# Layer-norm statistics by accumulator outputs and ScalarE squares in an attention and mixture-of-experts layer on eight cores

## The chip, the cores and the metric

One Trainium2 chip, all 8 cores, each with its own share of the data and no exchange between them. The metric is the device time of the slowest core, in microseconds. TensorE multiplies matrices, VectorE and ScalarE work element by element, GpSimd (POOL) casts and issues DMAs, SyncE (SP) issues DMAs. Each engine runs its own instructions in the order of the program and waits for the others on semaphores.

## The reference

The input x has 16 sequences of 4096 tokens of width 1024; each core takes two. The layer is single-head causal attention, a residual addition and a layer norm, then a mixture of 32 experts (hidden width 128, the 4 best of 32 by a router) with a shared expert of width 512, again a residual addition and a layer norm. Cut to what matters:

```python
def _layernorm(x, axis=-1, eps=1e-5):
    m = jnp.mean(x, axis=axis, keepdims=True)
    v = jnp.var(x, axis=axis, keepdims=True)
    return (x - m) / jnp.sqrt(v + eps)

x = _layernorm(x + attention(x, WQ, WK, WV))      # causal softmax(q k^T / 32) v
x = _layernorm(x + ffn(x, router_w, gate_w, up_w, down_w, sgate_w, sup_w, sdown_w))
```

The norm is over the 1024 features of one token. The change concerns the two norms.

## The kernel before

Each core works on its two sequences (batches b = 0 and 1) one after the other, and then on the feed-forward part of both together. Operations are recorded in program order by `B.op(engine, function, reads, writes)`, which keeps for each buffer who wrote and who read it, and puts semaphore waits in front of an operation for what it depends on. One `B.op` can hold several instructions; others wait for its last one. Each engine then runs its own list strictly in that order.

**Attention, per batch.** K^T and V of the batch are computed first into SBUF (L306 to L340). Then a loop over 32 tiles T of 128 query tokens (L642) does, in this program order: every fourth tile, `emit_Q(g)`, the Q projection of four tiles (TensorE L403, evacuated by ScalarE L409, through PSUM banks 0 and 1); `emit_S(T)`, the scores of tile T; `emit_C(T)`, its softmax correction; and `make_TA(T-1)`, the attention output and the norm of the tile before.

`emit_S(T)` goes over the visible keys in chunks of 1024 columns: TensorE L436 writes a pair of PSUM banks (0 and 1, then 2 and 3, in turn), VectorE adds the mask to the last block (L444), takes the maximum (L450) and negates it (L455), ScalarE takes the exponential with its sum as an accumulator output (L461). A third chunk reuses the first one's banks and waits for its exponential. T below 8 has one chunk, T from 8 two, from 16 three, from 24 four. `emit_C(T)` makes the common maximum and the rescaling of the chunks on VectorE (L473 to L495).

`make_TA(T)` first flushes what was left of the tile before that: the cast of the normalised tile to bf16 on POOL (L612), 8 transposes on TensorE into the PSUM tile p7 (L618), the copy out on VectorE (L623), the store (L625). Then the probabilities are transposed, 8 blocks at a time, into p6 and p7 in turn (L523), copied by ScalarE (L533), and multiplied with V into banks 4 and 5 (L546, L550). The second group of transposes needs p7, and so waits for L623. Behind the last multiplication comes the norm: `res_add` on VectorE (L567 and L571: PSUM times the reciprocal softmax sum plus the residual, into x1tF), `bn_stats` on the two halves (L587, L588), `bn_aggr` (L590, mean and variance), eps added (L592), ScalarE Ln and Exp with scale -0.5 (L595, L598), VectorE subtracts the mean and multiplies (L601), SP stores the tile (L606).

On VectorE the norm of tile T-1 so stands behind `emit_C(T)` and ahead of the maxima of `emit_S(T+1)`. On ScalarE, L595 and L598 stand ahead of the evacuations of `emit_Q` and of the exponentials of `emit_S(T+1)`.

**Feed-forward.** A router (L714 to L779), then for each of 32 experts and 4 shared slices the gate and up matmuls (L825 to L839) with Silu on ScalarE (L846, L847).

**Down projection.** A loop over 64 tiles of 128 tokens: TensorE makes 72 matmuls of 512 columns into banks 0 and 1 or 2 and 3, by tile in turn (L969 to L978); VectorE adds the residual (`res2`, L986, L988), `bn_stats` (L993, L994), `bn_aggr` (L996), eps (L998), ScalarE Ln and Exp (L1001, L1004), VectorE normalises (L1007), SP stores (L1011).

## Time and profile before

| | us |
|---|---|
| median of 3 runs | 6330.45 |
| the three runs | 5781.43, 6330.45, 6476.28 |
| the profiled execution | 5774.57 |
| its span on the slowest core (core 6) | 5773.0 |
| spans of the eight cores | 5724.4 to 5773.0 |
| TensorE busy | 4874.5 (84% of the span) |
| VectorE busy | 1753.8 (30%) |
| ScalarE busy | 758.6 (13%) |
| GpSimd busy | 408.4 (7%) |

The profile is of one execution, on its slowest core. Busy times overlap between engines. Matmuls are pipelined, so that one is on record for longer than the distance to the next. The idle time of an engine before an instruction is put down to what released it; where several were waited for, to the one that came last.

### The profile page before, as it was taken

To read this page: it belongs to the slowest core of one execution; us is meant where nothing else is said; L and a number is where in the kernel's file an instruction comes from. 1 tells how busy PE (TensorE), PEld (TensorE's weight loads), DVE (VectorE), ACT (ScalarE), POOL (GpSimd) and SP (SyncE) were. 2 spreads that over 40 slices of the span, in tenths; PEclk is the share of its full clock that TensorE was granted. 3 is DMA by queue.
4 is the path that set the end of the run, shared out by engine and by line. 5 is a ranking of instruction groups with operands and counts; after the bars stand their busy time and mean duration, and the time that the engine had idled before them with its cause. 6 is when DMAs were issued, how large, how long until landed. Compare 5 with 4: busy or idle time off the path is not lost.

```text
span 5773.0 us, 62594 instructions; the slowest of 8 cores (5724.4 to 5773.0 us)
## 1 busy us (share of the span) xinstructions
PE 4874.5 (84%) x23456; PEld 2236.3 (39%) x23456; DVE 1753.8 (30%) x3048; ACT 758.6 (13%) x1507; POOL 408.4 (7%) x549
## 2 busy tenths in 40 slices
PE   6957777758767777734999999999999989999999
PEld 2423333323333333322444444444444434444444
DVE  2323332223233323225333333233333312222222
ACT  0012222210022222201111111111111110000000
POOL 0000000000000000000111111011111100000000
PEclk9978999989988999966999999999999999999999
DMA  4142221023232110041555555456665534444543
GB/s 67 28 100 62 54 54 34 31 56 52 44 88 70 52 44 30 28 140 48 134 133 135 132 135 118 95 133 137 135 132 138 135 86 141 154 131 144 159 132 102
DMA packets 368727, 551.60 MB, mean 96 GB/s; under 512 B 228784, under 2 KB 261808, under 8 KB 364464
## 3 DMA queue, kind: packets, MB, share of 16 engines
q0 software_dynamic: 241296, 303.17, 25.9%
q1 hardware_dynamic: 127136, 244.43, 12.8%
q8 instruction: 194, 3.18, 0.2%
q14 instruction: 101, 0.83, 0.1%
HBM read 480.53 MB, written 160.43 MB: 111 GB/s over the span
## 4 chain that ended last, share of the span: by engine, by line
PE 76%; DVE 9%; DMA 6%; issue 4%; ACT 3%; DVEq 0%; POOL 0%; ACTq 0%; SPq 0%; POOLq 0%
PE pp L825 8%; PE pp L827 8%; PE pp L839 8%; PE pp L837 8%; PE pp L969 8%; PE pp L971 8%; PE pp L546 5%; PE pp L550 5%; PE pp L436 4%; PE pp L403 3%; DMA arena<-gw 2%; DMA arena<-xT 2%; PE pp L306 2%; PE pp L308 2%; PE pp L333 2%
## 5 line engine op out<-in xcount | busy, mean ns | idle before, releaser
L825 PE MATMUL pp<-arena 128*128 128x512 bf16 x2304 | 882.2, 383 | 34.1 <-DMA arena<-gw 33.8
L827 PE MATMUL pp<-arena 128*128 128x512 bf16 x2304 | 881.4, 383 | 0.0
L837 PE MATMUL pp<-arena 128*128 128x512 bf16 x2304 | 873.2, 379 | 0.0
L839 PE MATMUL pp<-arena 128*128 128x512 bf16 x2304 | 873.2, 379 | 0.0
L969 PE MATMUL pp<-arena 128*128 128x512 bf16 x2048 | 777.1, 379 | 34.2 <-DMA arena<-sas 34.2
L971 PE MATMUL pp<-arena 128*128 128x512 bf16 x2048 | 776.9, 379 | 0.0
L546 PE MATMUL pp<-arena 128*128 128x512 bf16 x1056 | 462.2, 438 | 121.1 <-ACT arena L533 114.2
L436 PE MATMUL pp<-arena 128*128 128x512 bf16 (+3 forms) x2304 | 477.3, 365 | 52.7 <-ACT arena L461 33.3
L864 DVE TENSOR_TENSOR arena<-arena,pp 128x512 f32<-128x512 f32 x256 | 176.1, 688 | 1125.7 <-PE pp L839 1125.7
L550 PE MATMUL pp<-arena 128*128 128x512 bf16 x1056 | 456.6, 432 | 0.0
L846 ACT ACTIVATE arena<-pp 128x512 f32<-128x512 f32 x288 | 172.0, 597 | 1719.4 <-PE pp L827 1719.4
L825 PEld LDWEIGHTS pp<-arena 128*128 128x128 bf16 x2304 | 227.2, 99 | 317.5 <-issue 52.3
L436 PEld LDWEIGHTS pp<-arena 128*128 128x128 bf16 x2304 | 219.8, 99 | 311.2 <-issue 83.8
L827 PEld LDWEIGHTS pp<-arena 128*128 128x128 bf16 x2304 | 227.0, 99 | 274.9 <-issue 9.0
L839 PEld LDWEIGHTS pp<-arena 128*128 128x128 bf16 x2304 | 225.5, 98 | 271.8
L837 PEld LDWEIGHTS pp<-arena 128*128 128x128 bf16 x2304 | 225.5, 98 | 271.8
L869 DVE TENSOR_TENSOR arena<-arena 128x1024 bf16<-128x1024 f32 x256 | 313.7, 1225 | 53.0 <-DVE arena L866 53.0
L969 PEld LDWEIGHTS pp<-arena 128*128 128x128 bf16 x2048 | 200.6, 98 | 276.9 <-issue 35.8
L523 PE MATMUL p<-idb,arena 128*128 128x128 bf16 x1056 | 105.5, 252 | 238.2 <-DVE arena L623 238.2
L403 PE MATMUL pp<-arena 128*128 128x512 bf16 x1024 | 231.0, 384 | 80.4 <-DMA arena<-xT 60.5
L971 PEld LDWEIGHTS pp<-arena 128*128 128x128 bf16 x2048 | 200.5, 98 | 242.0 <-issue 0.8
L306 PE MATMUL pp<-arena 128*128 128x512 bf16 x512 | 196.5, 384 | 111.4 <-DMA arena<-xT 102.2
(100 smaller groups left out, 3959.9 us busy)
## 6 DMA issues: line engine op xcount, KB each, us to landing
arena<-ws POOLq DMA_DIRECT2D x256, 512.0 KB, 5.3
hps<-arena SPq DMA_DIRECT2D x128, 512.0 KB, 2.7
arena<-hps POOLq DMA_DIRECT2D x16, 4096.0 KB, 22.2
arena<-xT POOLq DMA_DIRECT2D x32, 1024.0 KB, 10.8
arena<-x SPq DMA_DIRECT2D x64, 512.0 KB, 4.2
x1s<-arena SPq DMA_DIRECT2D x64, 512.0 KB, 2.9
arena<-x1s SPq DMA_DIRECT2D x64, 512.0 KB, 5.2
y<-arena SPq DMA_DIRECT2D x64, 512.0 KB, 3.3
```

Source lines behind the costliest of these rows:

```text
L306: inst = e.matmul(p[bA][:, :], st, xtq_sl(s0, k, 0, 512), start=(k == 0), stop=(k == KD - 1))
L403: inst = e.matmul(p[bk][:, :], st, xtqBs[sl][:, k * 512:(k + 1) * 512], start=(k == 0), stop=(k == KD - 1))
L436: inst = e.matmul(ppair[pr][:, 512 * sbi: 512 * sbi + wseg], st, a1[:, k * S + 1024 * c + 512 * sbi: k * S + 1024 * c + 512 * sbi + wseg], ...
L546: inst = e.matmul(p[4][:, :], st, a1[:, VB + tt * 1024: VB + tt * 1024 + 512], start=fi, stop=la)
L550: inst = e.matmul(p[5][:, :], st, a1[:, VB + tt * 1024 + 512: VB + (tt + 1) * 1024], start=fi, stop=la)
L825: inst = e.matmul(p[0][:, :], st, x1tr_sl(h, k, n0l, n0l + 512), start=(k == 0), stop=(k == KD - 1))
L827: inst = e.matmul(p[1][:, :], st, x1tr_sl(h, k, n0l + 512, n0l + 1024), start=(k == 0), stop=(k == KD - 1))
L837: inst = e.matmul(p[2][:, :], st, x1tr_sl(h, k, n0l, n0l + 512), start=(k == 0), stop=(k == KD - 1))
L839: inst = e.matmul(p[3][:, :], st, x1tr_sl(h, k, n0l + 512, n0l + 1024), start=(k == 0), stop=(k == KD - 1))
L869: B.op("dve", lambda e, hb=hb, pos=pos, ws_=wslot: e.tensor_tensor(out=hb[:, pos * 1024:(pos + 1) * 1024], in0=t1[:, :], in1=wful[ws_][:, ...
L969: inst = e.matmul(p[b0][:, :], st, a1[:, c * D: c * D + 512], start=(c == 0), stop=False)
L971: inst = e.matmul(p[b1][:, :], st, a1[:, c * D + 512: (c + 1) * D], start=(c == 0), stop=False)
```

## The change

Both norms get their statistics in another way. In the attention norm, `res_add` gives an accumulator output for each half (sx2, the sums of the 512 elements). The two `bn_stats` and the `bn_aggr` are gone. ScalarE squares the two halves of x1tF with accumulator outputs (sq2); the squares themselves go to PSUM banks 4 and 5, where nobody reads them. VectorE makes the mean (reduce_sum of sx2, times 1/D) and its square, then the sum of sq2, times 1/D minus the squared mean, and adds eps. Ln, Exp and the normalisation stay, the latter with the new mean.

```diff
                     e.scalar_tensor_tensor(
                         out=x1tF[:, 0:512], in0=p[4][:, :],
                         scalar=linv[:, q:q + 1],
-                        in1=xres[q][:, 0:512], op0=ALU.mult, op1=ALU.add)
+                        in1=xres[q][:, 0:512], op0=ALU.mult, op1=ALU.add,
+                        accum_out=sx2[:, 0:1])
...
-                def bns1(e):
-                    e.bn_stats(bnb[:, 0:6], x1tF[:, 0:512])
-                    return e.bn_stats(bnb[:, 6:12], x1tF[:, 512:1024])
-                B.op("dve", bns1, reads=[x1fB], writes=[bnbB])
-                B.op("dve", lambda e: e.bn_aggr(bna[:, :], bnb[:, :]),
-                     reads=[bnbB], writes=[bnaB])
+                def sqp(e):
+                    e.activation(out=p[4][:, :], in_=x1tF[:, 0:512],
+                                 func=AF.Square, accum_out=sq2[:, 0:1])
+                    return e.activation(out=p[5][:, :], in_=x1tF[:, 512:1024],
+                                        func=AF.Square, accum_out=sq2[:, 1:2])
+                B.op("act", sqp, reads=[x1fB], writes=[sq2B, pB[4], pB[5]])
+                B.op("dve", lambda e: e.reduce_sum(
+                    mn1[:, :], sx2[:, :], axis=AX.X), reads=[sx2B], writes=[mn1B])
                 B.op("dve", lambda e: e.tensor_scalar(
-                    out=rstd[:, :], in0=bna[:, 1:2], scalar1=EPS, scalar2=None,
-                    op0=ALU.add), reads=[bnaB], writes=[rstdB])
+                    out=mn1[:, :], in0=mn1[:, :], scalar1=1.0 / D, scalar2=None,
+                    op0=ALU.mult), reads=[mn1B], writes=[mn1B])
+                B.op("dve", lambda e: e.tensor_tensor(
+                    out=m2t[:, :], in0=mn1[:, :], in1=mn1[:, :], op=ALU.mult),
+                    reads=[mn1B], writes=[m2tB])
+                B.op("dve", lambda e: e.reduce_sum(
+                    rstd[:, :], sq2[:, :], axis=AX.X), reads=[sq2B], writes=[rstdB])
+                B.op("dve", lambda e: e.scalar_tensor_tensor(
+                    out=rstd[:, :], in0=rstd[:, :], scalar=1.0 / D,
+                    in1=m2t[:, :], op0=ALU.mult, op1=ALU.subtract),
+                    reads=[m2tB], writes=[rstdB])
+                B.op("dve", lambda e: e.tensor_scalar(
+                    out=rstd[:, :], in0=rstd[:, :], scalar1=EPS, scalar2=None,
+                    op0=ALU.add), reads=[rstdB], writes=[rstdB])
...
-                    out=x1tF[:, :], in0=x1tF[:, :], scalar1=bna[:, 0:1],
+                    out=x1tF[:, :], in0=x1tF[:, :], scalar1=mn1[:, :],
```

The norm of the down projection is changed in the same way, with t2 in place of x1tF. Its residual addition, a `tensor_tensor` before, becomes a `scalar_tensor_tensor` with the scalar 1.0 and an accumulator output, and the squares go to the tile's own two banks:

```diff
-                e.tensor_tensor(out=t2[:, 0:512], in0=p[b0][:, :],
-                                in1=xrC[s][:, 0:512], op=ALU.add)
+                e.scalar_tensor_tensor(
+                    out=t2[:, 0:512], in0=p[b0][:, :], scalar=1.0,
+                    in1=xrC[s][:, 0:512], op0=ALU.mult, op1=ALU.add,
+                    accum_out=sx2[:, 0:1])
...
+            def sqp2(e, b0=b0, b1=b1):
+                e.activation(out=p[b0][:, :], in_=t2[:, 0:512],
+                             func=AF.Square, accum_out=sq2[:, 0:1])
+                return e.activation(out=p[b1][:, :], in_=t2[:, 512:1024],
+                                    func=AF.Square, accum_out=sq2[:, 1:2])
+            B.op("act", sqp2, reads=[t2B], writes=[sq2B2, pB[b0], pB[b1]])
```

## Rows read from the trace of the kernel before

**Rows 1.** The header of the page.
```profile
span 5773.0 us, 62594 instructions; the slowest of 8 cores (5724.4 to 5773.0 us)
```

**Rows 2.** Stretches: length, busy us of PE, PEld, DVE, ACT, POOL, clock, DMA.
```profile
284.00:1286.00 1002.00, 698.09 (x3504) 328.00 (x3504) 294.23 (x648) 206.06 (x393) 42.77 (x45) 0.88 0.22 55
...
4735.00:5773.00 1038.00, 996.13 (x4608) 451.12 (x4608) 241.07 (x450) 27.26 (x129) 39.79 (x33) 0.98 0.45 140
```

**Rows 3.** Waits of TensorE: waiter <- releaser: us in total, times, longest.
```profile
PE p L523 <- DVE arena L623: 238.2, 48, 6.5
...
PE p L618 <- POOL arena L612: 54.3, 16, 7.0
...
PE pp L436 <- ACT arena L461: 33.3, 24, 1.9
PE pp L403 <- ACT arena L409: 19.9, 15, 1.5
...
PE p L618 <- DVE nmx L455: 15.1, 4, 4.3
...
PE p L618 <- DVE mxs L450: 6.8, 2, 3.4
PE p L618 <- DVE pp L444: 5.1, 2, 2.5
```

**Rows 4.** Timeline of a late attention tile: start, length, engine, line [idle before <-releaser].
```profile
2366.62 0.74 DVE L571 SCALAR_TENSOR_TENSOR arena<-pp,linv,arena 128x512 f32<-128x512 f32 x1
2367.47 0.70 DVE L587 BATCH_NORM_STATS2 bnb<-arena 128x6 f32<-128x512 f32 x1
...
2369.17 0.15 DVE L592 TENSOR_SCALAR rstd<-bna 128x1 f32<-128x1 f32 x1
2369.42 0.20 ACT L595 ACTIVATE rstd<-rstd 128x1 f32<-128x1 f32 x1 [5.81 <-DVE rstd L592]
...
2370.03 0.81 DVE L601 TENSOR_SCALAR arena<-arena,bna,rstd 128x1024 f32<-128x1024 f32 x1 [0.70 <-ACT rstd L598]
...
2372.33 1.11 ACT L461 ACTIVATE arena<-pp,nmx 128x1024 bf16<-128x1024 f32 x1 [2.41 <-DVE nmx L455]
...
2373.34 0.19 ACT L461 ACTIVATION_READ_ACCUMULATOR arena<-pp,nmx 128x1 f32 x1
...
2373.89 6.21 PE L436 MATMUL pp<-arena 128*128 128x512 bf16 x32 [1.34 <-ACT arena L461]
...
2387.27 1.01 PE L523 MATMUL p<-idb,arena 128*128 128x128 bf16 x8 [6.27 <-DVE arena L623]
```

**Rows 5.** Timeline beside S(15) of batch 0, the mask on VectorE.
```profile
602.09 0.30 DVE L444 TENSOR_TENSOR pp<-pp,cmf 128x128 f32<-128x128 f32 x1 [0.42 <-PE pp L436]
```

**Rows 6.** Groups by line and shape: count, busy us, mean ns, idle before.
```profile
L846 ACT ACTIVATE arena<-pp 128x512 f32<-128x512 f32 x288 | 172.0, 597 | 1719.4 <-PE pp L827 1719.4
...
L461 ACT ACTIVATE arena<-pp,nmx 128x512 bf16<-128x512 f32 x8 | 5.5, 688 | 9.8 <-DVE gm L473 5.2 <-DVE nmx L455 4.6
```

**Rows 7.** Timeline, two small dependent operations of VectorE.
```profile
2061.26 0.16 DVE L483 TENSOR_TENSOR al<-al,sums 128x3 f32<-128x3 f32 x1 [1.05 <-ACT al L479]
2061.53 0.16 DVE L487 TENSOR_REDUCE lv<-al 128x1 f32<-128x3 f32 x1
```

**Rows 8.** Groups by line: ScalarE's table loads, first and last of three.
```profile
L409 ACT ACT_TABLE_LOAD x1 | 1.3, 1283 | 317.9 <-PE pp L403 317.9
...
L1001 ACT ACT_TABLE_LOAD x1 | 1.3, 1283 | 58.1 <-DVE rstd L998 58.1
```

**Rows 9.** Stretches behind a wait of TensorE, as in rows 2.
```profile
2387.30:2391.30 4.00, 4.00 (x16) 1.99 (x17) 0.00 (x0) 0.00 (x0) 0.00 (x0) 0.50 0.29 66
1725.20:1726.80 1.60, 1.05 (x16) 0.91 (x16) 0.77 (x5) 1.25 (x3) 0.00 (x0) 1.00 1.01 259
```

**Rows 10.** Timeline, eight transposes each behind a wait of TensorE.
```profile
1680.08 1.01 PE L618 MATMUL p<-idb,arena 128*128 128x128 bf16 x8 [3.40 <-DVE mxs L450]
...
1725.29 0.61 PE L618 MATMUL p<-idb,arena 128*128 128x128 bf16 x8 [2.53 <-DVE pp L444]
```

More of the change, by code:

```diff
@@ L202, in build_program @@
     bna = sb("bna", (128, 2), F32)
+    sx2 = sb("sx2", (128, 2), F32)
+    sq2 = sb("sq2", (128, 2), F32)
+    mn1 = sb("mn1", (128, 1), F32)
+    m2t = sb("m2t", (128, 1), F32)
     rstd = sb("rstd", (128, 1), F32)
@@ L573, in res_add @@
                         scalar=linv[:, q:q + 1],
-                        in1=xres[q][:, 512:1024], op0=ALU.mult, op1=ALU.add)
+                        in1=xres[q][:, 512:1024], op0=ALU.mult, op1=ALU.add,
+                        accum_out=sx2[:, 1:2])
                 B.op("dve", res_add, reads=[pB[4], pB[5], linvB[q], xresB[q]],
-                     writes=[x1fB])
+                     writes=[x1fB, sx2B])
                 if DBG:
@@ L601, in emit @@
                 B.op("dve", lambda e: e.tensor_scalar(
-                    out=x1tF[:, :], in0=x1tF[:, :], scalar1=bna[:, 0:1],
+                    out=x1tF[:, :], in0=x1tF[:, :], scalar1=mn1[:, :],
                     scalar2=rstd[:, :], op0=ALU.subtract, op1=ALU.mult),
-                    reads=[bnaB, rstdB], writes=[x1fB])
+                    reads=[mn1B, rstdB], writes=[x1fB])
                 n0 = (b * TPB + T) * 128
@@ L985, in res2 @@
             def res2(e, b0=b0, b1=b1, s=nt % 2):
-                e.tensor_tensor(out=t2[:, 0:512], in0=p[b0][:, :],
-                                in1=xrC[s][:, 0:512], op=ALU.add)
-                return e.tensor_tensor(out=t2[:, 512:1024], in0=p[b1][:, :],
-                                       in1=xrC[s][:, 512:1024], op=ALU.add)
-            B.op("dve", res2, reads=[pB[b0], pB[b1], xrCB[nt % 2]], writes=[t2B])
-            def bns2(e):
-                e.bn_stats(bnb[:, 0:6], t2[:, 0:512])
-                return e.bn_stats(bnb[:, 6:12], t2[:, 512:1024])
@@ L995, in build_program @@
-            B.op("dve", bns2, reads=[t2B], writes=[bnbB2])
-            B.op("dve", lambda e: e.bn_aggr(bna[:, :], bnb[:, :]),
-                 reads=[bnbB2], writes=[bnaB2])
-            B.op("dve", lambda e: e.tensor_scalar(
-                out=rstd[:, :], in0=bna[:, 1:2], scalar1=EPS, scalar2=None,
-                op0=ALU.add), reads=[bnaB2], writes=[rstdB2])
+                e.scalar_tensor_tensor(
+                    out=t2[:, 0:512], in0=p[b0][:, :], scalar=1.0,
+                    in1=xrC[s][:, 0:512], op0=ALU.mult, op1=ALU.add,
+                    accum_out=sx2[:, 0:1])
@@ new lines, in res2 @@
+                return e.scalar_tensor_tensor(
+                    out=t2[:, 512:1024], in0=p[b1][:, :], scalar=1.0,
+                    in1=xrC[s][:, 512:1024], op0=ALU.mult, op1=ALU.add,
+                    accum_out=sx2[:, 1:2])
+            B.op("dve", res2, reads=[pB[b0], pB[b1], xrCB[nt % 2]],
+                 writes=[t2B, sx2B2])
+            def sqp2(e, b0=b0, b1=b1):
[3 more added lines that the diff above has]
+                                    func=AF.Square, accum_out=sq2[:, 1:2])
@@ new lines, in build_program @@
+            B.op("act", sqp2, reads=[t2B], writes=[sq2B2, pB[b0], pB[b1]])
+            B.op("dve", lambda e: e.reduce_sum(
+                mn1[:, :], sx2[:, :], axis=AX.X), reads=[sx2B2], writes=[mn1B2])
+            B.op("dve", lambda e: e.tensor_scalar(
+                out=mn1[:, :], in0=mn1[:, :], scalar1=1.0 / D, scalar2=None,
+                op0=ALU.mult), reads=[mn1B2], writes=[mn1B2])
+            B.op("dve", lambda e: e.tensor_tensor(
+                out=m2t[:, :], in0=mn1[:, :], in1=mn1[:, :], op=ALU.mult),
+                reads=[mn1B2], writes=[m2tB2])
@@ new lines, in build_program @@
+            B.op("dve", lambda e: e.reduce_sum(
+                rstd[:, :], sq2[:, :], axis=AX.X), reads=[sq2B2], writes=[rstdB2])
+            B.op("dve", lambda e: e.scalar_tensor_tensor(
+                out=rstd[:, :], in0=rstd[:, :], scalar=1.0 / D,
+                in1=m2t[:, :], op0=ALU.mult, op1=ALU.subtract),
+                reads=[m2tB2], writes=[rstdB2])
+            B.op("dve", lambda e: e.tensor_scalar(
+                out=rstd[:, :], in0=rstd[:, :], scalar1=EPS, scalar2=None,
+                op0=ALU.add), reads=[rstdB2], writes=[rstdB2])
@@ L1007, in build_program @@
             B.op("dve", lambda e, s=nt % 2: e.tensor_scalar(
-                out=outb[s][:, :], in0=t2[:, :], scalar1=bna[:, 0:1],
+                out=outb[s][:, :], in0=t2[:, :], scalar1=mn1[:, :],
                 scalar2=rstd[:, :], op0=ALU.subtract, op1=ALU.mult),
-                reads=[t2B, bnaB2, rstdB2], writes=[outBB[nt % 2]])
+                reads=[t2B, mn1B2, rstdB2], writes=[outBB[nt % 2]])
             out_toks.append(B.op("sp", lambda e, s=nt % 2, nt=nt: e.dma_start(
```

2 lines of the change are left out of this document (added).

## The prediction

> **What bounds the kernel now.** I read the header of the page first, for the execution that the sum is made against: its span is 5773.0 us [rows 1]. It took 5774.57 us from outside, 1.6 us more than its span. The median of the three runs shown, 6330.45 us, lies 9.6% above it and the lowest, 5781.43 us, 0.1%; my forecast is for an execution like the profiled one.
>
> Then the busy times by stage [rows 2]. The change touches two stages. In an attention stage (batch 0 is shown, 284 to 1286 us; batch 1 runs the same code) TensorE works 698 of 1002 us, VectorE 294, ScalarE 206: no engine is full, so a chain of waits sets the time. In the last stage, the down projection, TensorE works 996 of 1038 us: it is the bound, and the normalisation there runs beside it.
>
> So the question is which TensorE waits in attention end with the normalisation. The view of waits for TensorE [rows 3] has these: 24 at L618 (the transposes of the previous normalised tile; rows of 16, 4, 2 and 2), 24 at L436 (third chunk of the scores, waits for the softmax exponential), and 15 at L403 (Q projection, waits for ScalarE's evacuation), 14 of them at the start of a group of four tiles other than the first (one is the first group's, before any normalisation). The 48 waits at L523 (238.2 us) are longer, but come after these in the same chain. 24 + 24 + 14 = 62. There are 64 normalisations in attention; the two left over are those that run beside S(15) of each batch.
>
> The timeline of a late tile [rows 4] shows the order. The last matmul of the attention output ends, VectorE adds (L567, L571), takes statistics (L587 to L592), ScalarE makes the reciprocal root (L595, L598), VectorE normalises (L601, start 2370.03), and only behind it, in order on VectorE, stands the maximum of the first score chunk, which the exponential L461 (2372.33) waits for, which TensorE's third chunk waits for: 1.34 us idle. From there TensorE's own scores run, then maxima, rescaling and the copy L623 follow, and L523 has waited 6.27 us. A delay of the normalisation goes through all of it one for one. In the first tile of a group it goes through ScalarE, in whose queue the evacuations L409 stand behind L595 and L598. In the short tiles (under 16) it goes by L601 to the POOL cast L612, which L618 waits for. Only beside S(15) is there room: VectorE there still waits 0.42 us for TensorE before the mask L444 [rows 5].
>
> **The change, per tile in attention.** Interval before, from the end of L571 (2366.62 + 0.74 = 2367.36) to the start of L601 (2370.03): 2.67 us [rows 4].
>
> Interval after, step by step:
> - The two accumulator outputs of L567 and L571. No row shows one on VectorE. On ScalarE the accumulator read of L461 starts 1.01 us into a 1.11 us instruction and lasts 0.19, so it lengthens it by 0.09 [rows 4]. I take 0.1 each, 0.2 together; bounds 0 and 0.38 (two whole reads of 0.19).
> - Handover VectorE to ScalarE: L592 starts 2369.17, lasts 0.15, L595 starts 2369.42: 0.10 [rows 4].
> - Two squares of 128x512 with accumulators. L846, a 512-wide float activation, takes 597 ns, L461 of that width, with a bias from memory, 688 [rows 6]. The square has no such bias: 0.60, plus 0.09 for the read, less what adjacent instructions overlap: 1.30 for the pair. Bounds: 1.1 (no read, some overlap) and 1.58 (2 x (0.69 + 0.10)). I take 1.30, since L846's form is the nearest. The source is SBUF and the target PSUM, which no row shows together.
> - Back to VectorE 0.10, then reduce_sum, the fused multiply and subtract, and the eps addition. Small dependent VectorE operations start 0.27 us apart (L483 to L487) [rows 7]: 2 x 0.27, and 0.25 from the last to ScalarE, as L592 to L595 has it.
> - L595 to L601 unchanged: 0.61.
>
> Sum: 0.20 + 0.10 + 1.30 + 0.10 + 0.54 + 0.25 + 0.61 = 3.10, so +0.43 us. By the low bounds 2.70 (+0.03), by the high ones 3.56 (+0.89). The removed statistics (1.70 us, L587 to L592) are work that VectorE no longer has, but it stands idle for the squares instead, because the reduce_sum of the squares waits for them in its queue ahead of L601 and of everything behind. The three new operations on the mean (3 x 0.27 = 0.8) fit into the 1.5 us of that idle time: nothing; without that cover they would cost 0.8 per tile.
>
> 62 x 0.43 = 27 us.
>
> **Edits costed at nothing.** ScalarE takes 1.3 us more per tile at 206 of 1002 us busy [rows 2]; what stands behind the squares in its queue (Ln, Exp, the evacuations, the next exponentials) stood behind Ln already and is delayed by the same 0.43, not by more. The squares overwrite banks 4 and 5 and free them later; the next attention output, which needs them, comes after the scores and the transposes. No DMA is added or moved; the store L606 and the residual load follow 0.43 later and have a whole tile. In the down projection a tile has 996 / 64 = 15.6 us of TensorE work and the two bank pairs alternate, so the whole chain of a tile (1.4 us of additions, 3.1 us as above, 0.8 us of normalising) stays beside it; only behind the last tile do they show, with +0.5 us. Cover gone, they would cost 64 x 0.5 = 32 us.
>
> Sum: 5774.6 + 27 + 0.5 = 5802 us, +0.5%.
>
> **The rivals.**
>
> Table loads. The page's groups hold three ACT_TABLE_LOADs in all, of 1283 ns each (first L409, last L1001) [rows 8]: one at the first Copy of attention, after which Copy, Exp and Ln run on without another for both batches, one for Silu, one for Ln again. Whether Square belongs with Copy, Exp and Ln no row tells. If it does not, each tile loads twice, before Square and before Ln, on the chain: 2 x 1.283 = 2.57 us. 62 x (0.43 + 2.57) + 3 (the last tile) = 189, which gives 5964 us (+3.3%). The waits at L436 would then be over 4 us, and TensorE's clock may fall there too (below), which gives up to 6040. This is the case on the other side of 2%. It decides from 115 us / 62 = 1.86 us per tile; one load per tile would be 62 x (0.43 + 1.28) = 106 us and stays under. For it: Silu did need a load. Against: three functions already share one, and a square is as plain as a copy. 13 in 100.
>
> On this the Trainium skill (ScalarE: Activation LUTs, Table sets: the hidden batching unit) says that functions come in sets, that cheap ones such as copy, relu, identity and abs are in each, and that exp and ln share one. This trace agrees for Copy, Exp and Ln with its one load. It does not name square among the cheap. It gives 2.66 us for a switch; with that the rival, as an estimate, would be 62 x (0.43 + 5.32) = 357 us, 6132 us; a load in this trace takes 1.283 us, and nothing beside it is on record.
>
> The clock. After the 6.27 us wait TensorE's granted clock is 0.50, its 1.2 GHz level, for the next 4 us [rows 9]: 2.0 us lost at each such fall. After a 2.53 us wait it is 1.00 (2.4 GHz), and eight transposes take 0.61 us; after one of 3.40 us they take 1.01 [rows 9, 10]. The waits at L436 and L403 grow from 1.34 and about 1.4 (19.9 over 14) to some 1.8, short of the 2.53 that left the clock full; only the two waits of 2.53 reach 3.0, between the two levels seen, 2 x 2.0 us at most. Should it fall at all the same, 24 + 14 of them cost 38 x 2.0 = 76 us: 5878 us (+1.8%). 5 in 100.
>
> A slow accumulating form. If VectorE's accumulating addition took twice its 0.74 us, that is 1.5 us more per tile, 62 x 1.93 = 120: 5895 us (+2.1%). Nothing in the trace speaks for it; L461's accumulate adds only its read. 3 in 100.
>
> The squares hidden. If they ran beside other VectorE work, the 1.70 us removed less 0.54 added would be a gain, -1.16 x 62 = -72: 5703 us (-1.3%). Against it: VectorE is in order and waits for their sum. With a case of no effect at all (5775), 5 in 100. Over 2% of gain would need more per tile than the statistics cost.
>
> **How the numbers follow.** The forecast has 74 in 100; its own range, from the bounds, is 62 x 0.03 to 62 x 0.89 and the tail: 5777 to 5830 us. The range of 8 in 10 reaches down for no effect with 0.2% of spread (5765) and up over the clock's case (5880); left out are the table loads, the slow form and most of the gain. About 2% is what a measurement of this kernel can tell from no change: slower by over 2% is 0.13 + 0.03 = 0.16, faster 0.02, within 0.82.
>
> **What would show it.** Right: still three table loads; in a late tile 3.1 us from the end of the second addition to the normalisation, with VectorE idle about 1.5 us of it for the squares; the wait at L436's third chunk 1.8 us instead of 1.34; the waits after it as before; the down projection stage as long as before. Wrong: a load before each Square (128 or more), another clock behind the grown waits, accumulating additions well over 0.74 us, or TensorE waiting in the down projection.

## Result, and the profile after

| | before | after |
|---|---|---|
| lowest of all | 5771.32 us | 5791.14 us |
| median of all | 5830.76 us (12 runs) | 5816.73 us (11 runs) |
| ratio | 1 | 1.0045, 95% interval 1.0026 to 1.0064 |
| forecast | | 5802 us, range 5765 to 5880 |

The changed kernel is 0.45% slower, 26 us, which is within 2%. Its median of 5816.73 us lies in the range. In some executions of either kernel the cores of one die run at a lower clock and the time is some per cent longer; the ratio leaves them out, but the medians above hold them and so stand the other way round, and so does the 6330.45 us ahead of the prediction, of which 5802 us would be 8% less, a gain that no run shows. The profiled execution of after took 5998.08 us; one of its cores:

```profile
core 1: 5789.1 us, clock 0.934
```

All rows of after below are of core 1, whose clock of 0.934 is near the 0.936 of the core shown of before.

The stretches first, with the columns of [rows 2]: the attention of batch 0, then the down projection.

```profile
284.00:1286.00 1002.00, 700.52 (x3504) 328.76 (x3504) 271.84 (x776) 248.61 (x521) 40.76 (x42) 0.88 0.21 54
4750.00:5789.00 1039.00, 997.28 (x4613) 451.44 (x4611) 197.10 (x706) 112.68 (x385) 39.72 (x33) 0.98 0.43 139
```

In attention VectorE has gone from 294 to 272 us and ScalarE from 206 to 249: the work did move. Still neither is full. In the down projection TensorE works 997 of 1039 us, as before.

The timeline of the same late tile as in [rows 4], from the additions to the third chunk's matmuls:

```profile
2382.15 0.75 DVE L572 SCALAR_TENSOR_TENSOR arena<-pp,linv,arena 128x512 f32<-128x512 f32 x1 [19.38 <-PE pp L555]
2382.82 0.08 DVE L572 DVE_READ_ACCUMULATOR arena<-pp,linv,arena 128x1 f32 x1
2382.82 0.75 DVE L577 SCALAR_TENSOR_TENSOR arena<-pp,linv,arena 128x512 f32<-128x512 f32 x1
2383.50 0.08 DVE L577 DVE_READ_ACCUMULATOR arena<-pp,linv,arena 128x1 f32 x1
...
2383.73 0.60 ACT L594 ACTIVATE pp<-arena 128x512 f32<-128x512 f32 x1 [3.93 <-DVE arena L577]
...
2384.20 0.16 DVE L604 TENSOR_TENSOR m2t<-mn 128x1 f32<-128x1 f32 x1
2384.26 0.19 ACT L594 ACTIVATION_READ_ACCUMULATOR pp<-arena 128x1 f32 x1
2384.36 0.58 ACT L596 ACTIVATE pp<-arena 128x512 f32<-128x512 f32 x1
2384.88 0.19 ACT L596 ACTIVATION_READ_ACCUMULATOR pp<-arena 128x1 f32 x1
2385.17 0.15 DVE L607 TENSOR_REDUCE rstd<-sq 128x1 f32<-128x2 f32 x1 [0.80 <-ACT pp L596]
2385.43 0.16 DVE L609 SCALAR_TENSOR_TENSOR rstd<-rstd,m2t 128x1 f32<-128x1 f32 x1
2385.70 0.15 DVE L613 TENSOR_SCALAR rstd<-rstd 128x1 f32<-128x1 f32 x1
2385.95 0.20 ACT L616 ACTIVATE rstd<-rstd 128x1 f32<-128x1 f32 x1 [0.88 <-DVE rstd L613]
...
2386.55 0.81 DVE L622 TENSOR_SCALAR arena<-arena,mn,rstd 128x1024 f32<-128x1024 f32 x1 [0.70 <-ACT rstd L619]
...
2390.41 6.21 PE L441 MATMUL pp<-arena 128*128 128x512 bf16 x32 [1.67 <-DVE mxs L455]
```

From the end of the second addition (2382.82 + 0.75 = 2383.57) to the normalisation (2386.55) it is 2.98 us, where it was 2.67. The squares and their reads run from 2383.73 to 2385.07. VectorE makes the mean beside them (L604 is the last of its three operations) and then stands idle 0.80 us for their sum. TensorE's wait at the third chunk of the scores has grown from 1.34 to 1.67 us. The view puts it down to VectorE's maximum, because that ended last before it; what the matmuls need is the exponential of the first chunk (L466, L461 before), whose read ends at 2390.05 (2389.86 + 0.19), and they start 0.36 us behind it, as they do in [rows 4] (2373.53 and 2373.89).

The waits of TensorE, as in [rows 3]:

```profile
PE p L528 <- DVE arena L644: 236.1, 48, 6.5
PE p L639 <- POOL arena L633: 58.2, 16, 7.2
PE pp L441 <- DVE mxs L455: 36.8, 22, 1.7
...
PE pp L408 <- ACT arena L414: 24.5, 15, 1.8
...
PE p L639 <- DVE nmx L460: 13.3, 3, 4.6
...
PE p L639 <- DVE mxs L455: 11.7, 3, 4.1
...
PE p L639 <- DVE pp L449: 6.0, 2, 3.1
...
PE pp L441 <- DVE nmx L460: 3.8, 2, 1.9
```

The same waits in the same places. The 24 at L639 (before L618) have grown from 81.3 to 89.2 us together, the 24 at L441 (before L436) from 33.3 to 40.6, the 15 at L408 (before L403) from 19.9 to 24.5: 19.8 us in all. L528 (before L523) has still 48 of 5 us each.

The table loads, from the groups by line:

```profile
L414 ACT ACT_TABLE_LOAD x1 | 1.3, 1283 | 315.9 <-PE pp L408 315.9
L867 ACT ACT_TABLE_LOAD x1 | 1.3, 1283 | 8.1 <-PE pp L848 8.1
L1042 ACT ACT_TABLE_LOAD x1 | 1.3, 1283 | 0.9 <-DVE rstd L1039 0.9
```

There are three, as before: Square has none, neither between Copy and Ln in attention nor behind Silu, where the load stands at L1042, the first Ln of the down projection.

### The profile page after: what moved, and what is told of

Read it like the earlier page. It is cut to its first block, busy times and chain, and to the rows that moved or that the text cites. A ratio compares the mean times of both kernels' runs of the same rounds, so it can differ in the third digit from the quotient of the medians.

```text
span 5996.5 us, 64193 instructions; the slowest of 8 cores (5774.7 to 5996.5 us)
## 1 busy us (share of the span) xinstructions
PE 5088.5 (85%) x23456; PEld 2287.5 (38%) x23456; DVE 1665.1 (28%) x3560; ACT 929.1 (15%) x2019; POOL 407.4 (7%) x549
## 4 chain that ended last, share of the span: by engine, by line
PE 78%; DVE 7%; DMA 6%; ACT 4%; issue 4%; DVEq 0%; POOL 0%; ACTq 0%; SPq 0%; POOLq 0%
PE pp L991 9%; PE pp L993 9%; PE pp L846 8%; PE pp L848 8%; PE pp L860 8%; PE pp L858 8%; PE pp L441 5%; PE pp L551 5%; PE pp L555 5%; PE pp L408 3%; DMA arena<-xT 2%; PE pp L310 2%; PE pp L312 2%; DMA arena<-gw 2%; PE pp L337 2%
## 5 line engine op out<-in xcount | busy, mean ns | idle before, releaser
L441 PE MATMUL pp<-arena 128*128 128x512 bf16 (+3 forms) x2304 | 476.7, 364 | 60.5 <-DVE mxs L455 36.8
L991 PEld LDWEIGHTS pp<-arena 128*128 128x128 bf16 x2048 | 221.7, 108 | 345.3 <-issue 331.1
L846 PEld LDWEIGHTS pp<-arena 128*128 128x128 bf16 x2304 | 227.4, 99 | 313.3 <-issue 47.5
L441 PEld LDWEIGHTS pp<-arena 128*128 128x128 bf16 x2304 | 219.5, 98 | 318.3 <-issue 91.7
L993 PEld LDWEIGHTS pp<-arena 128*128 128x128 bf16 x2048 | 221.7, 108 | 311.1 <-issue 296.8
L848 PEld LDWEIGHTS pp<-arena 128*128 128x128 bf16 x2304 | 227.2, 99 | 275.9 <-issue 10.5
L858 PEld LDWEIGHTS pp<-arena 128*128 128x128 bf16 x2304 | 225.4, 98 | 271.8
L860 PEld LDWEIGHTS pp<-arena 128*128 128x128 bf16 x2304 | 225.5, 98 | 271.8
L528 PE MATMUL p<-idb,arena 128*128 128x128 bf16 x1056 | 106.0, 253 | 236.1 <-DVE arena L644 236.1
L408 PE MATMUL pp<-arena 128*128 128x512 bf16 x1024 | 231.4, 385 | 84.4 <-DMA arena<-xT 59.9
L1008 DVE SCALAR_TENSOR_TENSOR arena<-pp,arena 128x512 f32<-128x512 f32 x64 | 44.3, 692 | 901.6 <-PE pp L1000 859.5
```

The source lines that it names most:

```text
L408: inst = e.matmul(p[bk][:, :], st, xtqBs[sl][:, k * 512:(k + 1) * 512], start=(k == 0), stop=(k == KD - 1))
L441: inst = e.matmul(ppair[pr][:, 512 * sbi: 512 * sbi + wseg], st, a1[:, k * S + 1024 * c + 512 * sbi: k * S + 1024 * c + 512 * sbi + wseg], ...
L846: inst = e.matmul(p[0][:, :], st, x1tr_sl(h, k, n0l, n0l + 512), start=(k == 0), stop=(k == KD - 1))
L848: inst = e.matmul(p[1][:, :], st, x1tr_sl(h, k, n0l + 512, n0l + 1024), start=(k == 0), stop=(k == KD - 1))
L858: inst = e.matmul(p[2][:, :], st, x1tr_sl(h, k, n0l, n0l + 512), start=(k == 0), stop=(k == KD - 1))
L860: inst = e.matmul(p[3][:, :], st, x1tr_sl(h, k, n0l + 512, n0l + 1024), start=(k == 0), stop=(k == KD - 1))
```

## Experiments

Eight cores differ by some microseconds in where they wait, and only the attention stages can change much. So beside the ratio of times I use these readings of the records, taken on all eight cores and given as the median of them. **Stage** is the time from the first residual addition to the last normalisation of a batch, both batches together. **Interval** is that from the end of the second addition to the start of the normalisation. **Idle** is the part of a stage in which TensorE has no matmul on record, **busy** the rest. For the clock: **half** is the time in a stage in which the granted clock was at its 1.2 GHz level, in so many **stretches**. If the busy time inside such stretches is halved, 1215 to 1221 us of it are left in every kernel: the work is the same, and what busy has above 1221 is what the clock costs (134 us in before). Half of the half-rate time would be too much for that, since TensorE also waits in such stretches.

| kernel | ratio (95%) | interval | stage | idle | busy | half, in stretches |
|---|---|---|---|---|---|---|
| before | 1 | 2.66 | 1851.5 | 497 | 1355 | 379, 64 |
| after | 1.0045 (1.0026 to 1.0064) | 2.98 | 1877.8 | 513 | 1364 | 401, 64 |
| attention alone | 1.0025 (0.9994 to 1.0055) | 2.98 | 1875.3 | 513 | 1361 | 395, 63 |
| down projection alone | 0.9979 (0.9947 to 1.0010) | 2.66 | 1852.0 | 497 | 1356 | 379, 64 |
| more VectorE work | 1.0069 (1.0046 to 1.0091) | 2.98 | 1887.2 | 517 | 1370 | 416, 67 |
| squares twice | 1.0249 (1.0222 to 1.0275) | 4.19 | 1999.7 | 585 | 1415 | 546, 90 |
| first square early | 0.9929 (0.9889 to 0.9970) | 2.31 | 1821.9 | 475 | 1347 | 355, 61 |
| short chain | 0.9879 (0.9796 to 0.9962) | 1.67 | 1802.1 | 442 | 1360 | 375, 64 |
| norm moved | 0.9991 (0.9980 to 1.0003) | 9.37 | 1848.3 | 481 | 1367 | 465, 64 |
| moved, changed | 0.9994 (0.9981 to 1.0008) | 8.78 | 1848.9 | 479 | 1370 | 458, 63 |
| moved, short | 0.9913 (0.9892 to 0.9935) | 8.77 | 1805.8 | 450 | 1356 | 412, 64 |
| transposes late | (below) | 8.91 | 1757.3 | 419 | 1338 | 334, 63 |
| late, changed | 0.9833 (0.9811 to 0.9855) | 8.32 | 1754.8 | 420 | 1336 | 326, 59 |
| late, short | 0.9759 (0.9737 to 0.9781) | 8.32 | 1708.7 | 379 | 1329 | 282, 60 |

On two cores of after's profile, 4 and 5, the stage took 1940 us, on the other six 1875 to 1879; the median stands for the six.

The **theory**: the norm's statistics lie on a chain to TensorE's waits in attention, so that only their latency counts. The **rivals**: that the time comes from the down projection, from VectorE's load, or from the clock.

### The two halves of the change

The first kernel takes the change in attention and leaves the down projection as it was, the second the other way round.

> The changed norm in attention alone; the down projection as before. Chain theory (what counts is the time from the second residual addition to the normalisation, 2.67 us before and 2.98 with the change, passed on 62 times): 62 x 0.31 = +19 us, ratio 1.003. Rival, the cost sits in the down projection (its extra small operations): ratio 1.000 here. Rival, VectorE load (the 1.2 us per tile taken off VectorE pay): under 1.000.

> The changed norm in the down projection alone; attention as before. Chain theory: only the last tile shows, +0.3 to +0.5 us, ratio 1.000, and no new waits of TensorE in that stage. Rival, the cost sits in the down projection: +20 to +26 us, ratio 1.004.

Measured: the stage lengthens by 23.8 us with the change in attention alone (its cores 1872.1 to 1878.6, those of before 1849.9 to 1854.5, so they do not overlap) and by 0.5 with the other half. Of the 23.8 us, 16 are idle time of TensorE and 6 busy time, the clock's. The times agree, at 1.0025 and 0.9979, though both intervals reach 1 or pass it. With the change in the down projection alone, the waits of TensorE in that stage are one line:

```profile
PE pp L974 <- DMA arena<-sas: 33.3, 1, 33.3
```

It is the wait for the first data, which before has too. What follows: the cost is in attention, and the added work of the down projection, 64 tiles of it, is hidden behind TensorE.

### The same chain, longer

```diff
+                def sqp0(e):
+                    e.activation(out=p[4][:, :], in_=x1tF[:, 0:512],
+                                 func=AF.Square)
+                    return e.activation(out=p[5][:, :], in_=x1tF[:, 512:1024],
+                                        func=AF.Square)
+                B.op("act", sqp0, reads=[x1fB], writes=[pB[4], pB[5]])
```

> As the first kernel (changed norm in attention alone), with both squares made once more beforehand, without accumulator: about 1.25 us more on the same chain, nothing else. Chain theory: interval 4.2 us, 1.55 over before, 62 x 1.55 = +96 us, ratio 1.017, if the clock stays as it is; the wait of TensorE at the third score chunk grows from 1.34 to about 2.9 us, past the 2.5 us that left the clock full, and where it falls each costs up to 2 us more: up to +170 us, ratio 1.03. ScalarE load rival (ScalarE has 75% of its time free): about 1.003, as the first kernel.

Measured: 1.0249. Against before the interval has grown by 1.53 us and the stage by 148 us. One for one it would be 62 x 1.53 = 95. TensorE's idle time has grown by 88, so nearly all of the delay is passed on; its busy time has grown by 60 with the same work, which is the clock's part, with 90 half-rate stretches in place of 64. The rival of ScalarE's load (ratio about 1.003) falls. The timeline of a late tile and two stretches, ahead of a wait of TensorE and behind it, show where a new one comes from:

```profile
2508.37 7.90 PE L441 MATMUL pp<-arena 128*128 128x512 bf16 x32 [2.88 <-DVE nmx L460]
```

```profile
2499.70:2505.40 5.70, 5.70 (x27) 2.45 (x25) 2.46 (x10) 2.86 (x8) 0.00 (x0) 1.00 0.00 1
2508.40:2512.00 3.60, 3.60 (x10) 1.29 (x11) 0.00 (x0) 1.21 (x2) 0.00 (x0) 0.53 0.24 97
```

Ahead of the 2.88 us wait at the scores the granted clock was 1.00, behind it 0.53, and the 32 matmuls take 7.90 us, where after has 6.21. This is the rival of the clock, in a kernel whose waits are long enough for it. It does not come every time: over the eight cores, 153 of the 192 waits of about 3 us at the third chunk that had the full clock ahead of them have half-rate time in them or in the 3 us behind. In after the same wait is 1.67 us; of the 202 such waits of over 1.15 us at the scores (L441) 22 have it, in before 26 of 224, and the number of half-rate stretches is that of before.

### The same chain, shorter

The first kernel makes addition and square in halves, so that ScalarE squares the first half while VectorE adds the second. The second also folds the small operations: Square takes a scale of 1/32 (so that its sum is already divided by D), epsilon and one half's sum go into the mean's term beside the second square, and Ln takes that term as its bias.

```diff
+                B.op("act", lambda e: e.activation(
+                    out=rstd[:, :], in_=sq2[:, 1:2], func=AF.Ln,
+                    bias=m2t[:, :], scale=1.0),
+                    reads=[sq2cB, m2tB], writes=[rstdB])
```

> As the first kernel, but each half is an operation of its own, so that the square of half one runs on ScalarE beside the second residual addition; VectorE's work is the same as in the first kernel. Chain theory: of the two squares (1.3 us) only the second stays on the chain: interval about 2.30 us instead of 2.98, 0.37 less than before, 62 x -0.37 = -23 us, ratio 0.996. VectorE load rival: no difference from the first kernel, since the same instructions run.

> As the one before, and the small operations leave the chain: ScalarE squares x/32, VectorE makes the bias (eps minus the squared mean plus the mean square of half one) while the second square runs, and Ln takes that bias and the second accumulator itself. Chain theory: 0.1 + 0.7 + 0.1 + 0.6 = 1.5 to 1.6 us instead of 2.67, 62 x -1.1 = -68 us, ratio 0.988. Less gain than that if another chain takes over once TensorE no longer waits at the third score chunk (1.34 us) and the Q projection (1.4 us), which are all there is to win in 38 of the 62 tiles. VectorE load rival: VectorE has two small operations (0.5 us) fewer per tile than in the first kernel, 62 x -0.5 = -31 us against it at most, ratio about 0.998.

Measured: 0.9929 and 0.9879, with intervals of 2.31 and 1.67 us. Against attention alone the stage is 53 and 73 us shorter; TensorE's idle time has fallen by 38 and 71, where 62 times the shorter interval is 42 and 81. In the first kernel the clock gives another 13, in the second nothing. The rival of VectorE's load had no difference for the first kernel and at most 31 us for the second, and falls. The timeline of the second, one tile:

```profile
2391.53 0.75 DVE L582 SCALAR_TENSOR_TENSOR arena<-pp,linv,arena 128x512 f32<-128x512 f32 x1
2391.76 0.60 ACT L578 ACTIVATE pp<-arena 128x512 f32<-128x512 f32 x1 [4.13 <-DVE arena L572]
...
2393.25 0.29 ACT L612 ACTIVATE rstd<-sq,m2t 128x1 f32<-128x1 f32 x1
2393.95 0.81 DVE L622 TENSOR_SCALAR arena<-arena,mn,rstd 128x1024 f32<-128x1024 f32 x1 [0.79 <-ACT rstd L619]
2394.68 1.22 DVE L456 TENSOR_REDUCE mxs<-pp 128x1 f32<-128x1024 f32 x1
...
2396.25 1.11 ACT L467 ACTIVATE arena<-pp,nmx 128x1024 bf16<-128x1024 f32 x1 [2.41 <-DVE nmx L461]
2397.26 0.19 ACT L467 ACTIVATION_READ_ACCUMULATOR arena<-pp,nmx 128x1 f32 x1
...
2397.81 7.07 PE L442 MATMUL pp<-arena 128*128 128x512 bf16 x32 [0.38 <-ACT arena L467]
```

The square (L578) starts 0.23 us into the second addition (L582), and Ln (L612) reads the second square's sum itself, with no VectorE operation between. The waits of TensorE at the third chunk and the Q projection are now:

```profile
PE pp L442 <- ACT arena L467: 13.7, 26, 1.9
PE pp L409 <- ACT arena L415: 6.6, 14, 0.8
```

They are 0.5 us each, for 1.7 and 1.6 in after. In the tile shown the maximum still starts right behind the normalisation and the exponential behind that; its read ends at 2397.45, TensorE's own matmuls at 2397.43, and the next start 0.36 us behind, as before. So the chain through the norm is still the last one there, but only just: TensorE is ready when it ends, and a still shorter one could bring no more than these 0.4 us in such a tile. That is a part of why 71 us came and not 81. The latency of the chain, on ScalarE and VectorE together, sets the price in both directions; the change in itself (squares on ScalarE) is slower only in the form in which it waits for both additions and has three dependent operations behind.

### VectorE's load

One `bn_stats` over 512 elements, with a result that nobody reads, stands in the idle time that VectorE spends on the squares:

```diff
+                B.op("dve", lambda e: e.bn_stats(
+                    bnb[:, 0:6], x1tF[:, 0:512]), reads=[x1fB], writes=[bnbB])
                 B.op("dve", lambda e: e.reduce_sum(
```

> The first kernel (changed norm in attention alone) with one bn_stats of 512 elements (0.69 us), its result unused, put back on VectorE ahead of the sum of the squares, where VectorE waits for ScalarE. Chain theory: it lies in that idle time (about 1.6 us, of which 0.8 are filled), interval still 2.98, attention as long as in the first kernel, ratio 1.003. VectorE load rival: +0.69 us x 64 = +44 us on the first kernel, ratio 1.010.

```profile
2435.90 0.69 DVE L607 BATCH_NORM_STATS2 bnb<-arena 128x6 f32<-128x512 f32 x1
...
2437.87 0.81 DVE L624 TENSOR_SCALAR arena<-arena,mn,rstd 128x1024 f32<-128x1024 f32 x1 [0.70 <-ACT rstd L621]
```

Measured: 1.0069 (1.0046 to 1.0091), which is neither the 1.003 of the theory nor the 1.010 of the rival. The median interval is 2.98 us, that of after, with 0.69 us more of VectorE's work in each; in 72 of the 512 tiles of the eight cores it is longer (32 with attention alone), by 0.05 in the tile shown, where `bn_stats` ends at 2436.59, behind the squares. The stage is 12 us longer than with attention alone, 4 in idle time and 10 in busy time (the medians do not add up exactly); if VectorE's work had to be paid for, it would be 62 x 0.69 = 43. So most of the added work is hidden, and by the same measure the 1.70 us of statistics that the change takes off VectorE are worth little as a relief; that way round it was not tried. Most of the 12 us is the clock's: 67 half-rate stretches in place of 63. It is no scatter of the cores (1883.7 to 1888.2 us, with attention alone 1872.1 to 1878.6), but why these stretches come is open, and the two kernels were run on different occasions.

### The norm taken off the chain

If the theory is right, the change must cost nothing once the norm isn't on the chain. In the next kernels it is put off: its operations are queued behind the second chunk of the next tile's scores, so that those maxima come before it. In the short tiles, which have fewer chunks, they are queued ahead of the first, and there only the Q projection, every fourth tile, can come between: in the other short tiles the interval is that of the old order (2.66 us with before's norm).

```diff
             npc = (t_len + 1023) // 1024
+            if npc < 3:
+                flush_nm()
             for c in range(npc):
...
+                if c == 1:
+                    flush_nm()
```

Three kinds of norm stand there: that of before; that of the change, with the squares left right behind the additions, since they overwrite banks 4 and 5; and the short chain.

> The kernel before, with bn_stats, and the norm of a tile (all behind the residual addition) moved in program order: behind the second score chunk of the next tile where there are three or more chunks, else in front of its scores and so behind the Q projection. Chain theory: in tiles with three or more chunks it falls into the 3.4 us in which VectorE waits for TensorE's third chunk, and ScalarE evacuates Q without waiting; the waits at the third chunk (24 x 1.34) and at the Q projection (14 x 1.4) vanish, -52 us, ratio 0.991, the intervals get longer and cost nothing. Rival, VectorE's total work sets the end: the time comes back at the second group of transposes, ratio 1.000.

> The changed statistics in attention, squares right behind the residual addition, the rest of the norm moved as in the sixth experiment. Chain theory: where the norm is hidden the change costs nothing, and in the some 24 tiles where it is not it costs 0.3 each: the sixth kernel's time +7 us at most. VectorE relief theory: once the latency of the squares is hidden, 1.2 us of VectorE work less per tile pays where VectorE is the last link; 62 x -1.2 = -74 us at most against the sixth kernel, -15 to -40 likely.

> The short chain of the fifth experiment and the order of the sixth together. Chain theory: the sixth kernel's time less the gain of the short chain in the 24 tiles where the norm isn't hidden, 24 x -1.0 = -24 us: ratio about 0.987. VectorE relief theory: as the seventh kernel and two small operations less, 0.98.

Measured: 0.9991, 0.9994 and 0.9913. The first kernel was to be faster by the waits that it takes away (52 us), and it was not. The second was as expected, within 7 us of the first; the third was to gain 24 us of stage on the first and gained 42. The waits of TensorE, in the kernel with before's norm moved:

```profile
PE p L535 <- DVE arena L639: 186.7, 48, 6.5
PE p L634 <- POOL arena L628: 142.6, 45, 7.0
...
PE pp L446 <- ACT arena L471: 3.7, 2, 1.9
...
PE pp L411 <- ACT arena L417: 0.7, 1, 0.7
```

Those at the third chunk (L446, L436 in [rows 3]) and the Q projection (L411) are gone, and L535, the one behind them in the tile, has lost 51 us. But the transposes of the normalised tile (L634, before L618) now wait in 45 tiles for the later norm and its cast, and TensorE, in order, can do nothing else. One late tile:

```profile
2062.90 0.69 PE L634 MATMUL p<-idb,arena 128*128 128x128 bf16 x8 [3.85 <-POOL arena L628]
2067.41 1.01 PE L535 MATMUL p<-idb,arena 128*128 128x128 bf16 x8 [2.97 <-DVE arena L639]
```

All waits at L634 together have grown from 81.3 to 169.8 us. So the waits have mostly changed places: of the 52 us that were to go, idle time has lost 15. The clock takes back 12 of these (busy 1367 for 1355), and the stage is 3 us shorter. The time at half rate has grown by much more, 86 us (465 for 379) in the same number of stretches, but in only 28 of them TensorE was working. In the tile shown two waits of 3 to 4 us stand with 1.5 us of transposes between them. Per batch the eight tiles with three chunks, like this one, take 10.4 us more than in before, the eight with four 7.8 less, the short ones 2.8 less.

### The transposes behind the last matmuls

So the transposes were moved too, to where their source has long been ready:

```diff
             def emit():
-                flush_x1()
+                flush_nm()
...
                 emit_av(ngrp - 1)
+                flush_x1()
```

> The sixth kernel (bn_stats, norm moved), and the cast, the 8 transposes of the normalised tile and their copy moved in program order behind the attention output matmuls of the next tile. The sixth experiment left the time where it was because the transposes of the normalised tile stand first in TensorE's queue and wait for the norm wherever it is. If that is the cause, all waits of TensorE at them (170 us), and the 187 us at the second group of transposes, which waited for their PSUM tile alone, go: about -300 us, ratio 0.95, and more where the clock no longer falls. Rival, another engine's total work sets the end: the time comes back as waits at the scores or the attention output, ratio 0.98 to 1.00.

> The same order with the changed statistics in attention. Chain theory: with the norm off the chain neither its latency nor VectorE's work counts, the ninth kernel's time within 0.3%. VectorE relief theory: faster than the ninth kernel by up to 62 x 1.2 = 74 us (1.3%).

> The same order with the short chain of the fifth experiment. Chain theory: as the ninth kernel within 0.3%, the 50 us that the short chain was worth in the old order are gone. VectorE relief theory: the fastest of the three, 1 to 2% under the ninth.

Measured, for before's norm: two of its runs took 5673.10 and 5676.67 us, against a lowest of before of 5762.27 (7 runs) on the same chip, which is 1.5% less; the other two took 5852.12 and 6348.59 us, and there is no interval. Its stage is 94 us shorter, 77 in idle time and 17 in busy time. With the change's norm it is 0.9833, with the stage at 1754.8 for 1757.3: in sum the change costs nothing there, −2.5 us where it cost +26 on the chain. The waits of TensorE with before's norm:

```profile
PE pp L558 <- ACT arena L545: 365.0, 153, 6.6
PE p L635 <- POOL arena L629: 14.6, 2, 7.3
PE p L535 <- DVE arena L640: 1.5, 2, 0.8
```

The wait for the cast has gone from 142.6 to 14.6 us and that ahead of the probabilities' transposes from 186.7 to 1.5. What is left stands one step later, at the first matmul of the attention output (L558): it waits for ScalarE's copy of the transposed probabilities (L545), which stands in ScalarE's queue behind the last exponentials. Before had 114.2 us of this wait. The 365 us are why the gain is 94 us and not the 300 that I had expected; the ratio is in the rival's range (0.98 to 1.00) and the time came back where the rival had put it, at the attention output, though no engine is full (TensorE 688, VectorE 291, ScalarE 206 of 956 us in batch 0).

Is the norm off the chain in this order? In the tiles with three chunks it is not. It stands in VectorE's queue ahead of the mask and the maximum of the last chunk, which the last exponential and so the copy L545 wait for. The first row below is the first operation put off, the second the mask, in such a tile with before's norm; then the same two with the change's norm:

```profile
2061.76 0.68 DVE L601 BATCH_NORM_STATS2 bnb<-arena 128x6 f32<-128x512 f32 x1
...
2065.04 0.29 DVE L454 TENSOR_TENSOR pp<-pp,cmf 128x128 f32<-128x128 f32 x1
```

```profile
2058.45 0.14 DVE L613 TENSOR_REDUCE mn<-sx 128x1 f32<-128x2 f32 x1
...
2061.14 0.29 DVE L459 TENSOR_TENSOR pp<-pp,cmf 128x128 f32<-128x128 f32 x1
```

VectorE's mask follows the normalisation without a gap, 3.28 us behind the first row and 2.69 with the change, whose squares were made earlier and are no part of what is put off. So here the change shortens the chain, by 0.59 us a tile, and in the short tiles it lengthens it by 0.32 as ever. The time from tile to tile (medians over cores and batches, summed per batch) agrees: +4.2 us in the first 14 tiles and the last, where the norm still follows the additions at once (15 x 0.32 = 4.8), −5.0 in the eight with three chunks (8 x 0.59 = 4.7), −1.7 in the eight with four. The −2.5 us are a cost and a gain of the same chain; only in the tiles with four chunks, where VectorE idles ahead of the mask, is the norm off it.

The short chain in that order is the best kernel of the study: 0.9759, 0.9737 to 0.9781, the lowest time 5620.07 us. I had expected it to bring nothing over the ones before it, as the theory had it for a norm off the chain; the rival, relief of VectorE, had called it the fastest. It brings 46 us of stage, 40 of them idle time. Per batch 18.0 us of it are in the 15 tiles where the norm follows the additions at once and the interval is 1.31 us shorter (15 x 1.31 = 20), 1.6 in the eight with three chunks and 0.0 in the eight with four. So the expectation failed because the norm is still on the chain in those 15, and the theory's price for it holds; relief of VectorE should have shown in the others too.

## The prediction, step by step

**What failed.** Three steps. The sum was tied to an execution of 5774.57 us, so that as a forecast for the 6330.45 us shown it said 8% less, and the runs showed 0.45% more, 5791.14 us at the lowest for 5771.32. In the sum the term for VectorE's accumulators (0.20 us) was too large: measured 0.00. And the term of the clock was put at nothing: TensorE's matmuls lost 9 us to it. The mechanism, a longer chain through the norm that is passed on to TensorE's waits, was right.

**What bounds the kernel.** Right. The chain through the norm was on TensorE's waits in attention: its idle time moved with the interval in the kernels that lengthened it (after and attention alone +16 us, squares twice +88) and in the two that shortened it (−22 and −55), and the down projection did not move (997 us of TensorE's work for 996).

**The interval**, 2.67 to 3.10 forecast, 2.98 measured (+0.31 for +0.43). Its terms:

| | forecast | measured |
|---|---|---|
| accumulators of the two additions | 0.20 | 0.00 |
| second addition's end to the first square | 0.10 | 0.16 |
| the pair of squares, with reads | 1.30 | 1.34 |
| back, two operations, and to ScalarE | 0.10 + 0.54 + 0.25 | 0.88 (2385.07 to 2385.95) |
| Ln to normalisation | 0.61 | 0.60 |

The failed term is the accumulators. VectorE's read takes 83 ns, but the next instruction starts at the same time as the read (2382.82 in both rows), so it lengthens nothing: from the first addition's start to the second's end it is 1.42 us, and before it was 1.41 (2365.95 to 2367.36):

```profile
2365.95 0.75 DVE L567 SCALAR_TENSOR_TENSOR arena<-pp,linv,arena 128x512 f32<-128x512 f32 x1 [19.74 <-PE pp L550]
```

Nor did the first addition's read belong in an interval that begins at the second addition's end. I had sized the term after ScalarE's read, which ends behind its instruction: the first square ends at 2384.33, its read at 2384.45. What little there is comes behind the second addition, in the 0.16 of the handover (its read ends at 2383.58).

**The multiplier.** 62 x 0.31 = 19 us, not 27. The three waits named grew by 19.8 us on the core shown, so the count of 62 was right; TensorE's idle time as a whole grew by 16 (median of the cores), since a little comes off elsewhere. But the stage grew by 26 us. The step that failed here is that of the clock: I counted only new falls behind the grown waits, and said there would be none. Their number did not grow, 64 stretches in both; but they lasted longer, 6.3 for 5.9 us on average, which makes 22 us more at half rate, in 16 of which TensorE was working, and its busy time grew by 9 (6 with attention alone). A term too large by 8, one of 9 left out and 3 us that were not passed on made the sum come out at 0.48% for a measured 0.45%. That the number fits is partly luck.

**The wait at the third chunk.** Forecast 1.8 us, measured 1.67, with the delay passed on one for one (+0.33 for +0.31). Right, and the number is off by the accumulators. Where the forecast was for VectorE to idle some 1.5 us for the squares, less the 0.8 of the operations on the mean, it idles 0.80.

**Edits costed at nothing.** The three operations on the mean fitted beside the squares; ScalarE's added work (249 for 206 us in batch 0) shows in no wait beyond the delay; the down projection cost nothing that shows. Its addition, now a `scalar_tensor_tensor` with an accumulator, takes 692 ns, as the `tensor_tensor` of before. All right.

**The rivals.** The table loads fell with three loads in all. On the Trainium skill (ScalarE: Activation LUTs, Table sets: the hidden batching unit), which doesn't list square among the cheap functions: in this trace it ran without a load beside both sets in use. The slow form fell with 751 ns for an accumulating addition, before 0.74 us. The hidden squares fell as forecast, VectorE stands idle for them; but they could be half hidden by another order, which the early square showed (0.9929). The clock as the rival had it, a fall behind each grown wait, did not come in this kernel, and came with the doubled squares: there 26 more stretches go with 60 us more busy time, 2.3 us each, and 2 us was the right order. The reading that a wait of 2.53 us leaves the clock full held only for the 1.6 us behind it: from 1726.80 to 1728.80, in TensorE's next wait, the granted clock was 0.54.

**The starting point.** The sum was made against the profiled execution of 5774.57 us and not against the median shown, and the text said so. The lowest times of before, then 5781 and later 5771 us, bear the choice out. But the number 5802 us alone, set against the 6330 us of the table, reads as a gain of 8%: a forecast of a change should be given as a difference or a ratio, here +0.5%, beside the time.

## To carry to other kernels

Where a chain of waits sets the time and no engine is full, moving work to an idler engine brings nothing for the engine left, and costs or brings what it does to the chain's latency: write out that latency operation by operation, and start the moved part beside the piece ahead of it. That the choice of engine stops mattering once the work is off the chain is seen only in the eight tiles of a batch where it was off, where the three forms are within 1.7 us of each other; in the other 23 of 31 the price of its latency was still paid. And before work is moved in an in-order queue, look at what will stand at the head of the queue waiting for it, in each kind of tile: the norm moved alone brought nothing, and with its transposes moved as well 1.5%.

## What the runs showed of the hardware

- The delay of a chain has a second price in TensorE's clock even where the number of falls stays: with 0.31 us more per tile the half-rate stretches stayed 64 and grew from 379 to 401 us, and TensorE's busy time grew by 9 us with the same work (by 6 with attention alone). With 1.53 us more they became 90, with 546 us, and busy time grew by 60. What decides how long each stretch lasts is open; I only read it from the clock's records, and tried nothing that holds the waits and changes this alone.
- Time at the 1.2 GHz level costs only where TensorE works in it: with the norm moved it grew by 86 us, busy time in it by 28, and busy time as a whole by 12.
- In the kernel with the doubled squares a wait of 2.88 us was followed by a granted clock of 0.53, and the 1.67 us wait of after by 1.00 (2390.40 to 2396.60). Of the 192 waits of about 3 us at that place in the former, 153 had half-rate time in them or in the 3 us behind.
- VectorE's accumulator read is 83 ns and lies beside the next instruction; ScalarE's is 186 ns (a Square of 512 floats from SBUF to PSUM takes 601 ns, the next starts 0.63 us after its start, and a pair with both reads takes 1.34 us).
- Square ran between Copy, Exp and Ln, and behind Silu, without a table load of its own: three loads of 1283 ns in the whole kernel with 128 pairs of squares, as without them.
